# Cross keys and values made in self attention, the last attention's first keys in the experts, memory and gate in one phase, three score banks in cross attention

## The diff under test

- Cross attention's keys and values are made in self attention's phase, in banks that it has free there; the weights for them and the spreading DMAs move too. The matmuls that kept TensorE busy there (`keep_busy`, ten of them) go.
- The first query pair of cross attention is picked by ScalarE and GpSimd together. Transposed scores have three banks, with a table saying which bank each tile takes; halves run 3 ahead instead of 5, and the places of the side work in a pair are others.
- Last attention's first keys are made, split and repeated in the experts' phase; its query weights' split, the order of its loads, and the place of its first values (all seven parts beside the first scores) change in both large attentions. VectorE makes the second head of the first queries.
- Memory attention and gate are one phase. The x half of the gate is multiplied early (`zx`), `W_memT` and `W_gate` are multiplied into one right-hand side (`w_both`), exponentials, transposes and value products go chunk by chunk, and `MC` is gone.

```diff
@@ self_attention_phase @@
         @block.sync
         def _(sp):
+            load_cross_weights(sp, st, io)
+            sp.wait_ge(ck_ready, 4)
+            for p in range(4):
+                sp.wait_ge(cleared, KEYS_CLEARED[p])
+                spread_cross_keys(sp, st, p)
             load_experts_ahead(sp, st, io)
...
-            keep_busy(4)
+            for i in range(3):
+                cross_k(i)
             pe.wait_ge(st.self_loaded, 64)
             pe.wait_ge(z_ready, 1)
             for t in range(2):
                 project_qk(0, t)
+            cross_k(3)
+            cross_v(0)
             project_v(0)
-            keep_busy(0)
             for t in range(2):
                 turn_qk(0, t)
-            keep_busy(6)
+            for g in range(1, 4):
+                cross_v(g)
+            pe.wait_ge(cv_taken, 4)
             batch(B - 1, True)
@@ narrow_attention_phase (cross attention) @@
-    EARLY = 5
-    HALF_AT = (0, 2, 3, 5, 7, 8, 10, 12)
-    TURN_AT, PLACE_AFTER = 7, 4
+    EARLY = 3
+    HALF_AT = (0, 2, 3, 4, 6, 8, 9, 11)
+    TURN_AT, PLACE_AFTER = 10, 5
...
+    for n in range(KT * NP):
+        kept = n < KT * (NP - 1) and TURN_AT - TOPS_BEFORE <= n % KT <= TURN_AT + TOPS_BESIDE
+        in_bank[min(range(2 if kept else 3), key=lambda b: in_bank[b][-1] if in_bank[b] else b - 3)].append(n)
+    BANK_OF = {n: b for b, tiles in enumerate(in_bank) for n in tiles}
...
-        ps_st = [ph.ps(f"ps_st{i}", [P, BANK]) for i in range(2)]
+        ps_st = [ph.ps(f"ps_st{i}", [P, BANK]) for i in range(3)]
         ps_u = ph.ps("ps_u", [P, BANK])
-        ps_m = ph.ps("ps_m", [P, BANK])
+        ps_m = ps_st[2]
...
             make_q()
-            for i in range(4):
-                make_k(i)
-            for g in range(4):
-                make_v(g)
             for g in range(HALVES + EARLY):
                 half_scores(g)
@@ expert_mlp_phase @@
             for t in range(1, FT):
                 gate_and_up(t)
+                if t in K_AFTER:
+                    make_k(K_AFTER[t])
                 down(t - 1)
@@ grouped_attention_phase (first and last attention) @@
             for chunk in range(CHUNKS):
-                if first:
-                    pe.wait_ge(ctx_ready[chunk], 1)
                 if chunk == 2:
                     pe.wait_ge(x_ready, 1)
                     make_q(0)
-                make_k(0, chunk)
-                if chunk >= 2:
-                    make_v(0, chunk - 2)
+                if first:
+                    pe.wait_ge(ctx_ready[chunk], 1)
+                    make_k(0, chunk)
+            if not first:
+                pe.sem_inc(k_made, CHUNKS)
@@ memory_gate_phase, TensorE's order (new) @@
+            for t in range(NT):
+                for f in range(2):
+                    ins = pe.transpose(ps_t[t][:, f * P:(f + 1) * P], st.X[:, t, f * P:(f + 1) * P], st.ident[:, :])
+                ins.then_inc(x_turned, 1)
...
+            scores(0)
...
+                ins = pe.matmul(ps_g[:, Q:2 * Q], st.w_mem[:, f, :], st.w_gate[:, 2 + f, :], start=(f == 0), stop=(f == 1))
+            ins.then_inc(w_made, 1)
+            scores(1)
+            turn(0, 0)
+            turn(0, 1)
...
+                    ins = pe.matmul(ps_z[:, t * D:(t + 1) * D], st.XT[:, f, t * P:(t + 1) * P], st.w_gate[:, f, :],
+                                    start=(f == 0), stop=(f == 1))
+            ins.then_inc(zx_made, 1)
+            for g in range(NG):
+                pv(0, g)
+                if g + 2 < NG:
+                    turn(0, g + 2)
+            turn(1, 0)
+            output(0)
+            turn(1, 1)
+            for g in range(NG):
+                pv(1, g)
+                if g + 2 < NG:
+                    turn(1, g + 2)
+            output(1)
```

More of the change, by code:

```diff
@@ L395, in pv @@
[L395 to L438, removed]
+            def turn(qt, g):
+                pe.wait_ge(exped, NG * qt + g + 1)
+                if qt == 0 and g >= 2:
+                    pe.wait_ge(*taken(0, g - 2))
+                for k in TURN_GROUPS[g]:
+                    w = min(P, S - k * P)
+                    ins = pe.transpose(turn_bank[qt][g][0:w, (k % 4) * P:(k % 4 + 1) * P], probs[qt][:, k * P:k * P + w], st.ident[:, :])
+                ins.then_inc(turned, 1)
@@ new lines, in pv @@
+            def pv(qt, g):
+                pe.wait_ge(*taken(qt, g))
+                if g == 0:
+                    if qt == 0:
+                        pe.wait_ge(st.rows_loaded, 16)
+                        pe.wait_ge(w_taken, 1)
+                    else:
+                        pe.wait_ge(u_copied, 1)
+                for k in TURN_GROUPS[g]:
+                    w = min(P, S - k * P)
+                    ins = pe.matmul(ps_g[:, qt * P:(qt + 1) * P], st.ctx_rows[0:w, k, :], pT[qt][0:w, k, :],
+                                    start=(k == 0), stop=(k == KT - 1))
+                if g == NG - 1:
+                    ins.then_inc(pv_done, 1)
@@ new lines, in output @@
+            def output(qt):
+                pe.wait_ge(u_copied, qt + 1)
+                pe.wait_ge(*taken(0, 2 + qt))
+                for i in range(2):
+                    ins = pe.matmul(ps_t[qt][:, i * D:(i + 1) * D], u_sb[:, qt * P:(qt + 1) * P], w_both[:, i, :],
+                                    start=True, stop=True)
+                ins.then_inc(out_made, 1)
+            for t in range(NT):
+                for f in range(2):
+                    ins = pe.transpose(ps_t[t][:, f * P:(f + 1) * P], st.X[:, t, f * P:(f + 1) * P], st.ident[:, :])
+                ins.then_inc(x_turned, 1)
@@ new lines, in _ @@
+            pe.wait_ge(xT_made, 4)
+            pe.wait_ge(w_scaled_ready, 1)
+            for f in range(2):
+                ins = pe.matmul(ps_g[:, 0:Q], w_scaled[:, f, :], st.XT[:, f, :], start=(f == 0), stop=(f == 1))
+            ins.then_inc(g_made, 1)
+            pe.wait_ge(g_copied, 1)
+            scores(0)
+            pe.wait_ge(st.memory_loaded, 80)
+            for f in range(2):
+                ins = pe.matmul(ps_g[:, Q:2 * Q], st.w_mem[:, f, :], st.w_gate[:, 2 + f, :], start=(f == 0), stop=(f == 1))
@@ L458, in copy_turned @@
[L458 to L474, removed]
@@ new lines, in _ @@
+            dve.wait_ge(st.memory_loaded, 80)
+            dve.tensor_scalar(w_scaled[:, :, :], st.w_mem[:, :, :], D ** -0.5, None, ALU.mult).then_inc(w_scaled_ready, 1)
+            dve.wait_ge(x_turned, 2)
+            for f in range(2):
+                dve.tensor_copy(st.XT[:, f, P:2 * P], ps_t[1][:, f * P:(f + 1) * P]).then_inc(xT_made, 1)
+            dve.tensor_copy(w_both[:, 1, :], st.w_memT)
+            dve.wait_ge(zeros_ready, 1)
+            for i in range(NG):
+                take_max(0, i)
@@ new lines, in _ @@
+            join_max(0)
+            for i in range(NG):
+                take_max(1, i)
+            join_max(1)
+            for g in range(NG):
+                copy_turned(0, g)
+            dve.wait_ge(zx_made, 1)
+            dve.tensor_tensor(zx[:, :, :], ps_z[:, :].rearrange("p (t d) -> p t d", t=NT),
+                              st.b_gate.unsqueeze(1).to_broadcast([P, NT, D]), ALU.add).then_inc(zx_taken, 1)
+            invert(0)
+            copy_turned(1, 1)
+            gate_sum(0)
@@ new lines, in _ @@
+            copy_turned(1, 3)
+            invert(1)
+            apply_gate(0)
+            gate_sum(1)
+            apply_gate(1)
+            dve.wait_ge(stats_taken, NT)
+            chain = Chain(dve, chain_sem)
+            for j in range(NT):
+                dve.bn_aggr(rows[:, j, :], st.stats[:, j, :]).then_inc(chain_sem, 1)
+            chain.add(NT)
+            chain.wait()
+            chain(dve.tensor_tensor(root[:, :], rows[:, :, 0], rows[:, :, 0], ALU.mult))
+            chain(dve.tensor_tensor(rows[:, :, 1], rows[:, :, 1], root[:, :], ALU.add))
@@ L548, in grouped_attention_phase @@
+            dve.sem_inc(root_asked, 1)
+            dve.wait_ge(root_taken, 1)
+            chain(dve.reciprocal(root[:, :], root[:, :]))
+            for j in range(NT):
+                x = st.X[:, j, :]
+                chain(dve.scalar_tensor_tensor(out=x, in0=x, scalar=root[:, j:j + 1], in1=st.norm_w,
+                                               op0=ALU.mult, op1=ALU.mult))
+                tile_statistics(dve, st, j)
 def grouped_attention_phase(nc, st, io, name, heads, width, first):
@@ L652, in grouped_attention_phase @@
         q_copied = ph.sem("q_copied")
-        k_repeated = [ph.sem(f"k_repeated{i}") for i in range(CHUNKS)]
+        k_repeated = st.k_repeated[n]
         qk_split = ph.sem("qk_split")
         first_q_split = ph.sem("first_q_split")
+        first_q_copied = ph.sem("first_q_copied")
         rated = ph.sem("rated")
@@ L863, in rate @@
                     pe.wait_ge(q_copied, j + 1)
+                    if j == 0 and h:
+                        pe.wait_ge(first_q_copied, 1)
                     pe.wait_ge(k_repeated[chunk], 32 * (j + 1))
@@ L991, in copy_q @@
```

(106 more changed lines are left out.)

732 lines of the change are left out of this document (313 added, 419 removed).

## The program it belongs to

```python
# L0 and L3 (own weights each)
q, k, v = layernorm(x) @ Wq * 64 ** -0.5, ctx @ Wk, ctx @ Wv      # 16 heads of 64
x = x + tanh(attn_gate) * (softmax(where(mask, q @ k.T, neg_inf)) @ v) @ Wo
x = x + tanh(ff_gate) * gelu(layernorm(x) @ W1) @ W2
# L1: causal self attention, cross attention, experts
x = x + where(vm, sdpa(rotary(rms_norm(x) @ v_qkv)) @ v_dense, ...the same with l_qkv, l_dense)
x = x + sdpa(rms_norm(x) @ cq_w, ctx @ ck_w, ctx @ cv_w) @ cdense_w   # 16 heads of 8, no mask
mi = rms_norm(x)
x = x + where(vm, (silu(mi @ v_gate) * (mi @ v_up)) @ v_down, ...the same with l_*)
# L2: memory and gate
mem = ctx @ W_mem.T
mc = softmax(x @ mem.T / 16) @ mem
gate = sigmoid(concat([x, mc]) @ W_gate + b_gate)
x = rmsnorm(x + gate * mc)
```

## Baseline

| stretch of the span, us | what | length | TensorE busy | VectorE busy | ScalarE busy | granted clock |
|---|---|---|---|---|---|---|
| 0 to 22 | start of first attention | 22 | 9.91 | 9.85 | 12.62 | 1.00 |
| 336 to 353 | start of cross attention | 17 | 11.05 | 8.32 | 5.85 | 0.63 |
| 353 to 452 | cross attention, pairs | 99 | 90.69 | 71.76 | 50.39 | 0.84 |
| 486 to 508 | experts | 22 | 22.00 | 6.36 | 1.92 | 0.99 |
| 508 to 547 | experts' end, memory attention | 39 | 30.51 | 11.43 | 10.29 | 0.82 |
| 547 to 562 | gate | 15 | 7.25 | 5.69 | 3.38 | 0.65 |
| 562 to 575 | start of last attention | 13 | 7.89 | 8.83 | 9.28 | 0.75 |

### Its profile

The page is one execution under the profiler, slowest core; times in us unless marked ns, Lnnn a source line. Parts: engine busy times, 40 slices in busy tenths (PEclk is TensorE's granted clock), DMA queues, the critical chain, the costliest instruction groups (busy, mean ns, idle before and its releaser), DMA issues. The chain is left out here.

```text
span 804.9 us, 12857 instructions; the slowest of 8 cores (787.1 to 804.9 us)
## 1 busy us (share of the span) xinstructions
PE 693.4 (86%) x4214; PEld 524.8 (65%) x4214; DVE 457.7 (57%) x1103; ACT 414.9 (52%) x807; POOL 311.9 (39%) x320
## 2 busy tenths in 40 slices
PE   4699999999969898579999859784789999999868
PEld 3487778777647588345555438653677777787646
DVE  4576767877650423278577322233766768777660
ACT  5357766676533066025555630122577766676532
POOL 5356867766500070420100000001556867767500
PEclk9889999999987787666899979887799999999988
DMA  5624111111002500163240020203114111111000
GB/s 108 180 46 132 32 26 38 43 32 42 11 7 98 219 1 1 53 79 38 27 46 4 1 53 1 95 1 105 42 43 132 27 30 42 43 32 41 12 2 14
DMA packets 21201, 39.82 MB, mean 49 GB/s; under 512 B 4752, under 2 KB 17040, under 8 KB 20368
## 3 DMA queue, kind: packets, MB, share of 16 engines
q1 hardware_dynamic: 21136, 38.99, 19.9%
HBM read 21.72 MB, written 0.26 MB: 27 GB/s over the span
## 5 line engine op out<-in xcount | busy, mean ns | idle before, releaser
L702 POOL TENSOR_TENSOR L_attn_sums<-L_attn_sums,L_attn_probs 128x512 f32<-128x512 f32 (+1 forms) x154 | 197.8, 1284 | 79.8 <-ACT L_attn_probs L1028 73.8
L1028 ACT ACTIVATE L_attn_probs<-L_attn_ps_s,bias 128x512 f32<-128x512 f32 (+1 forms) x208 | 140.1, 687 | 101.9 <-PE L_attn_ps_s L896 98.6
L895 PE MATMUL L_attn_ps_s<-L_attn_qx,L_attn_kx 128*128 128x256 f32 (+1 forms) x416 | 114.6, 300 | 9.1 <-ACT L_attn_qo L1017 7.5
L896 PE MATMUL L_attn_ps_s<-L_attn_qo,L_attn_ko 128*128 128x256 f32 (+1 forms) x416 | 107.6, 283 | 0.0
L871 PE MATMUL L_attn_ps_x<-L_attn_kx,L_attn_qx 128*128 128x402 f32 x256 | 97.4, 390 | 7.4 <-DVE L_attn_parts L1124 5.4
L909 PE MATMUL L_attn_ps_u<-L_attn_probs,L_attn_v_sb 128*64 128x256 f32 (+1 forms) x832 | 100.4, 385 | 0.0
L895 PEld LDWEIGHTS L_attn_ps_s<-L_attn_qx,L_attn_kx 128*128 128x128 f32 (+1 forms) x416 | 77.7, 187 | 21.3 <-ACT L_attn_qo L1017 11.1
L1621 ACT ACTIVATE L_cross_probsT<-L_cross_ps_st 128x512 f32<-128x512 f32 (+1 forms) x104 | 60.3, 597 | 57.0 <-PE L_cross_ps_st L1415 55.0
L1124 DVE CUSTOM_DVE_ANT_0 L_attn_unread<-L_attn_ps_x,Bw 128x402 f32<-128x402 f32 x128 | 73.7, 576 | 22.2 <-PE L_attn_ps_x L871 18.9
L1124 DVE CUSTOM_DVE_ANT_0 Bw<-L_attn_ps_x,Bw 128x402 f32<-128x402 f32 x128 | 73.4, 573 | 20.9 <-PE L_attn_ps_x L871 17.5
L1114 DVE TENSOR_TENSOR L_attn_kx<-L_attn_ps_k,L_attn_ko 64x402 fp32r<-64x402 f32 x128 | 73.5, 575 | 18.2 <-ACT L_attn_ko L1003 16.0
(11 more groups left out here) (282 smaller groups left out, 1225.2 us busy)
## 6 DMA issues: line engine op xcount, KB each, us to landing
L_attn_kx<-L_attn_ko SPq DMA_DIRECT2D x128, 100.5 KB, 2.2
W<-in_L_mlp_w SPq DMA_DIRECT2D x4, 1024.0 KB, 7.7
L_cross_kx<-A SPq DMA_DIRECT2D x32, 100.5 KB, 3.5
Bw<-in_L_w_wo SPq DMA_DIRECT2D x2, 1024.0 KB, 9.4
A<-in_L_w_wq SPq DMA_DIRECT2D x2, 896.0 KB, 7.7
A<-in_L_w_wk SPq DMA_DIRECT2D x2, 448.0 KB, 4.2
ctx_rows<-in_ctx SPq DMA_DIRECT2D x1, 832.0 KB, 4.6
ctxT<-in_ctxT SPq DMA_DIRECT2D x4, 201.0 KB, 4.7
```

What stands on the lines that cost most here:

```text
L702: eng.tensor_tensor(total, total, tile, ALU.add).then_inc(added_up, 1)
L895: pe.matmul(out, kx[j % 2][h][:, keys], qx[j % 2][:, cols], start=True, stop=False)
L896: ins = pe.matmul(out, ko[j % 2][h][:, keys], qo[j % 2][:, cols], start=False, stop=True)
L1028: act.activation(probs[0:w, n % RING, :], ps_s[n % 2][0:w, :], ACT.Exp, bias=bias[0:w, k:k + 1]).then_inc(exped, 1)
```

## Measured

Run time went down by 6.4%.

The changed kernel takes 753 us (753.14 and 753.88 in two of its four timed executions) against 804.35 us; the ratio is 0.936, with a 95% interval of 0.932 to 0.941, so 51 us less.

A forecast was written before the change was run, and what follows sets the result against it. TensorE was taken to bound the kernel nearly everywhere except at joints between stages, where it waits for copies, norms and DMAs. Sum: 804.5 - 5 - 4 - 13 - 0 - 2 = 780.5, said as 781 us, range 768 to 793.

The forecast's parts named there:

- The loop of cross attention: Cross attention itself: a third score bank and fewer early halves take some of TensorE's 12.7 and 7.2 us waits, 4 us.
- The wait for the maxima: Cross attention itself: TensorE's wait of 7.2 us, of which bank and fewer early halves take some, within the 4 us.
- The start of first attention: First attention starts its scores a little earlier: 2 us gained.
- The base: Whole kernel: the 804.5 us from which the forecast subtracted its gains.
- the warning at its end: Attention stages: denser TensorE is granted less clock, 14 us lost, third bank gives nothing; 8 us remain, 796.
- Memory and gate: Output matmuls to last norm's transposes: 19.1 us become about 9, and chunk by chunk gives 3 more; together 13 us.
- The way from the output matmul to the next norm: End of memory and gate: 19.1 us to become about 9, with gated sum, sigmoid, three VectorE operations and norms left.
- the 3 us for working chunk by chunk: Memory and gate: turning and weighting chunk by chunk gives 3 us more, part of the 13.
- Start of cross attention: Only queries are made there, so scores begin near 343 instead of 352.11: 9 us gained, net 5 after self attention.
- Last attention's keys: Twelve matmuls, 4 to 5 us, enter the experts; the start of last attention loses 3 to 5 us; net nothing.
- Self attention: Takes key and value matmuls of about 9 us, replacing idle-filling ones of some 5 us: 4 us back.

## Looking back

### Why the prediction was wrong

The forecast was 781 us, from 804.5 less 24; measured were 753. Most mechanisms that it named were found, but two terms were far too small, and the base had a part in it that could go by itself.

**The loop of cross attention: 4 us were forecast, 14.0 measured.** This is the term that was mis-sized most. It was taken from two waits, 12.7 us for the exponentials and 7.2 for the maxima, of which "some" would go. The first was read on core 0, at a clock of 0.81 for part of the loop; on core 4, without that, it is 17.5 us for weight loads and 5.8 more for matmuls. With only the third bank taken away the loop took 110.4 us instead of 103.4, with only the old order put back 110.9, with both 115.4, and 117.4 in the kernel before. So the bank is worth 4.5 to 7.0 us and the order 5.0 to 7.5. The bank is seen in the row that was read (TensorE's waits for ScalarE fell from 15.3 to 8.2 us when it was added to the old order), only more of it went than was taken. The order's share is in rows that weren't read: weight loads waited 5.7 us for VectorE's inverted sums and scaled values with the old order, and 1.4 with the new. Together they show in the period of a pair, 12.6 to 13.5 us before and 12.4 and 10.2 after, and in the last pair, 22.0 us before and 17.0 after. The prediction looked at neither. The wait for the maxima, which it wanted to shorten too, grew from 7.2 to 10.0 us.

**The start of first attention: 2 us forecast, 11.3 measured.** The prediction saw only that scores would begin earlier. It overlooked a wait of 3.99 us in the first scores, where TensorE stood for the split of weights that had landed late behind a bulk load, and the half clock (1.2 GHz) around it: 13.7 us of the stretch from 21 to 49 us on the core that is compared here. With the early load alone, in the kernel before, first attention became 7.2 us shorter there, and 5.4 in the medians of the eight cores. That is the main part; the other 4 us, by values beside the scores and an earlier first score, were only read in the traces. Putting the late load into the changed kernel cost 6.5 us, but through another door: a small table behind the bulk came late for VectorE, TensorE waited 3.49 us for the result and then ran 7 us at 0.53. The changed kernel isn't free of this: its slowest core waited 2.05 us there, stood at half clock for 6.9 us, and took 229.5 us for first attention instead of 224.8.

The Trainium skill, "TensorE: Matmul & The Clock Gate", section "What's actually happening", has these two levels and says that "the default state is throttled, and activity releases the throttle"; the rows agree, as the clock fell behind each of these waits and was full from 21 to 49 us on core 4 of the changed kernel, which has neither.

**The base: 804.5 us was not the time of an undisturbed core.** In the kernel before, the profiled slowest core has long stretches at a granted clock of 0.81, and core 4 none: 804.9 against 787.1 us, of which 12.1 us lie in the stages with 0.81 and 5.7 in others. After the change they are 751.8 and 745.1, and no core has such a stretch before the last phase; of the 6.7 us between them 4.7 are the first attention just told. The difference, 11 us, was not in the sum at all; the warning at its end went the other way, that a denser TensorE would be granted less. Of 28 executions of the kernel before, 26 had a pair of cores at a mean clock of 0.905 or less; of 22 of the changed kernel and its variants with the merged phase, 8 had, and these went as low as 0.78. In the other 14, from which its 753 us come, the lowest core has 0.922. So the low clock became rarer and did not end. What takes the 0.81 away is not settled. With the two old memory phases put back, the stretches came again on six cores, from 486 to 488 us on, in memory attention; with the merged phase put into the kernel before they stayed on one pair, from 267 us on, in self attention. The kernel before has both kinds. So each half of the old kernel is enough to have them, and which instructions of self attention matter (the ten filling matmuls among them) wasn't tried.

The Trainium skill, in the same page under "Seeing it yourself", tells of a peak-current limit that takes the whole die to 13/16 of the clock, which is 0.81, as a third state beside the two. The records here have this third level; but they have it on pairs of cores (in the profiled execution of the kernel before, cores 6 and 7 and not 4 and 5 of the same die), so on the extent the measurement decides.

**What was right.** Memory and gate: 13 us forecast, 13.1 measured on the core compared; with the old phases put back the stage took 41.0 us instead of 29.2. The way from the output matmul to the next norm was put at 9 us and is 9.2; the 3 us for working chunk by chunk weren't tried apart. Start of cross attention: 9 forecast, 9.8 read in the traces; no run changed it alone. Last attention's keys: nothing forecast, 1.5 us gained (2.2 lost in the experts, 3.0 and 0.7 gained behind). Self attention, where cross attention's keys and values are made now, is a smaller miss: 4 us to pay forecast, 7.2 paid. No run tried it; the traces point to the clock for part of the other 3. On core 4 TensorE stands at half clock for 20.5 us of this stage instead of 10.6; on four cores of the changed kernel, with 14 us at half clock, the stage takes 65.8 to 65.9 us instead of 68.4 (a fifth, with 13.7 us, takes 67.5).

A sum in its warning was wrong, too: with 14 us lost to the clock and nothing from the third bank, 6 us remain of 24 and not 8, so 798 and not 796.

The main cause of the measured 51 us (53.1 between the two profiled spans) is thus no single edit: 14.0 us from the loop of cross attention (103.4 instead of 117.4), 13.1 from the merged phase, 11.3 from first attention, of which a late weight load is 7.2, 3.6 net from everything else that moved, and 11.1 that the slowest core gained beyond the one compared, mostly stretches at a clock of 0.81 that it no longer has. Shown by runs are 12 of the loop's 14 us, the merged phase, and the late load; what ended the stretches at 0.81 stays open.

### What to carry to other kernels

Read a tuned kernel's time on a core with an undisturbed clock, beside the slowest, before any sum: here the two were 18 of 805 us apart, 12 of them in stages at a clock of 0.81. Look for the loads that stand behind a bulk load in one queue; a wait of 3.5 to 4 us cost 5 to 7 us here, since TensorE came back at half its clock. And size a loop's gain from its period, its last turn and all of its waits, not from the two longest rows.

### What the runs showed of the hardware

- VectorE's operation on two 256-column operands in on-chip memory took 0.42 us alone (changed kernel, core 4) and 1.39 us while GpSimd added tiles (33.31 to 37.5 us with the second pair's weights loaded late). The changed kernel has 1.52 us for `vm` in its own such stretch. The Trainium skill, "SBUF — State Buffer", section "SBUF: two separate sides", says that the two engines' shared port pair is an exclusive lock when such an operation, with both inputs in SBUF, meets one of GpSimd that reads SBUF; the two durations agree.
- The granted clock knows a level of 0.81 that came on two neighbouring cores within 0.3 us of each other. In the eight cases in the four profiled executions that have it before their end, it was left again 159 to 162 us later, whatever ran: 118 to 143 us of that at 0.81 and the rest, in less busy phases, at half clock.
